# Moving the two empty slots of an attention pipeline from between a layer's graphs to behind the second one, and re-ordering transfers and side work around it

**Profile.** The page is one execution under the profiler, slowest core; times in us unless marked ns, Lnnn a source line. Parts: engine busy times, 40 slices in busy tenths (PEclk is TensorE's granted clock), DMA queues, the critical chain, the costliest instruction groups (busy, mean ns, idle before and its releaser), DMA issues.

```text
span 545.9 us, 7966 instructions; the slowest of 8 cores (539.4 to 545.9 us)
## 1 busy us (share of the span) xinstructions
PE 489.4 (90%) x2856; PEld 398.8 (73%) x2856; DVE 359.3 (66%) x788; ACT 340.3 (62%) x708; POOL 254.0 (47%) x276
## 2 busy tenths in 40 slices
PE   6978885998889999968899989999999989799795
PEld 6755674877667778747788868888787867678685
DVE  3785689668988886886546555553354565968853
ACT  2578766686789985977355454554434435569863
POOL 1486458362855632564426414436343344536340
PEclk9899999999999999998899999999999989999989
DMA  7101100000000000140140000000000020000011
GB/s 192 41 4 56 38 20 20 1 2 1 0 2 0 2 1 2 29 165 0 40 136 0 1 1 1 0 1 0 1 1 1 1 78 0 11 1 1 2 40 39
DMA packets 12679, 12.70 MB, mean 23 GB/s; under 512 B 1632, under 2 KB 10976, under 8 KB 12640
## 3 DMA queue, kind: packets, MB, share of 16 engines
q1 hardware_dynamic: 12640, 12.20, 7.6%
HBM read 11.14 MB, written 1.05 MB: 22 GB/s over the span
## 4 chain that ended last, share of the span: by engine, by line
PE 47%; ACT 23%; DVE 18%; issue 6%; POOL 4%; DMA 1%; SPq 0%; DVEq 0%; POOLq 0%; ACTq 0%
ACT L_probs L688 10%; PE L_front_ps L1597 9%; PE L_scores_ps L1597 7%; PE L_hp_ps L1987 6%; ACT L_pT L703 5%; DVE L_probs L865 4%; PE L_ha_ps L2011 4%; PE L_oT_ps L1168 3%; PE L_scores_ps L1064 3%; DVE L_pT L881 3%; PE L_pT_ps L1147 2%; PE L_scores_ps L1120 2%; PE L_scores_ps L1019 2%; DVE L_normed_x L815 1%; PE L_rows_ps L1064 1%
## 5 line engine op out<-in xcount | busy, mean ns | idle before, releaser
L568 POOL TENSOR_SCALAR L_probs<-L_probs,L_row_recip 128x512 f32<-128x512 f32 x128 | 87.2, 695 | 110.4 <-DVE L_row_recip L874 110.1
L688 ACT ACTIVATE L_probs<-L_probs,L_row_shift 128x512 f32<-128x512 f32 x128 | 91.7, 717 | 47.1 <-DVE L_row_shift L865 47.1
L881 DVE TENSOR_TENSOR L_pT<-L_pT_ps,L_pT 128x512 fp32r<-128x512 f32 x126 | 83.0, 684 | 13.6 <-ACT L_pT L703 12.6
L1147 PE MATMUL L_pT_ps<-ident,L_probs 128*128 128x128 f32 x504 | 71.9, 281 | 20.5 <-DVE L_pT L881 15.3
L1810 POOL TENSOR_TENSOR L_a<-L_a_full,L_a 128x512 fp32r<-128x512 f32 x32 | 41.5, 1301 | 101.5 <-ACT L_a_full L1843 101.4
L865 DVE CUSTOM_DVE_ANT_0 L_probs<-L_scores_ps,L_mask 128x512 f32<-128x512 f32 x128 | 80.8, 684 | 7.6 <-PE L_scores_ps L1120 7.6
L1147 PEld LDWEIGHTS L_pT_ps<-ident,L_probs 128*128 128x128 f32 x504 | 55.5, 142 | 41.1 <-DVE L_pT L881 19.9
L1168 PE MATMUL L_oT_ps<-L_pT,L_v_sb 128*128 128x512 f32 x248 | 73.6, 419 | 3.6 <-ACT L_oT_part L672 3.5
L703 ACT ACTIVATE L_pT<-L_pT_ps 128x512 fp32r<-128x512 f32 x126 | 70.8, 595 | 6.3 <-PE L_pT_ps L1147 5.7
L1840 ACT ACTIVATE L_a<-L_a_full 128x512 fp32r<-128x512 f32 x32 | 20.3, 633 | 61.4 <-DVE L_a_full L1913 61.4
L1120 PE MATMUL L_scores_ps<-L_kT,L_qT 64*128 64x512 f32 x384 | 54.0, 410 | 3.5 <-DVE L_row_shift L865 1.5
(11 more groups left out here) (186 smaller groups left out, 858.9 us busy)
## 6 DMA issues: line engine op xcount, KB each, us to landing
L_first_stage<-L_qkv SPq DMA_DIRECT2D x6, 256.0 KB, 4.9
L_later_stage<-L_qkv SPq DMA_DIRECT2D x12, 128.0 KB, 2.3
res<-x SPq DMA_DIRECT2D x2, 512.0 KB, 8.4
L_w_stage<-L_W_cols SPq DMA_DIRECT2D x2, 512.0 KB, 6.4
L_attn_stage<-L_attn_t SPq DMA_DIRECT2D x4, 256.0 KB, 3.9
L_mix_stage<-L_A_w_t SPq DMA_DIRECT2D x4, 256.0 KB, 4.8
out<-res SPq DMA_DIRECT2D x4, 256.0 KB, 2.2
L_first_stage<-L_Wo SPq DMA_DIRECT2D x2, 256.0 KB, 6.2
```

The lines of the kernel that those rows point to most:

```text
L568: nc.gpsimd.tensor_scalar(part, part, row_recip[:, h % 4, q:q + 1], 1.0, ALU.mult, ALU.mult,).then_inc(probs_ready, 1)
L688: nc.scalar.activation(part, part, ACT.Exp, bias=row_shift[:, h % 4, q:q + 1], scale=-1.0, accum_out=row_sum[:, h % 4, q:q + 1],).then_inc ...
L881: nc.vector.tensor_tensor(pT[LO][:, i % RING], pT_bank(h, t), exact(pT[HI][:, i % RING]), ALU.subtract).then_inc(pT_lo, 1)
L1147: mm = nc.tensor.transpose(pT_bank(h, t)[:, q * P:(q + 1) * P], probs[:, h % 4, q, t * P:(t + 1) * P], ident[:])
```

**Old kernel.**

- Time, three runs: 547.2, 547.8, 564.33 us; median 547.8 us
- The profiled execution: 547.63 us; span of its slowest core 545.9 us
- Spans of the eight cores: 539.4 to 545.9 us
- Busy share: TensorE 90%, VectorE 66%, ScalarE 62%, GpSimd 47%
- Chain that ended last: TensorE 47%, ScalarE 23%, VectorE 18%, issue 6%, GpSimd 4%, DMA 1%

**Computes.**

```python
# layers 0 and 3: masked attention, 4 heads of 64
sim = where(adj, (q @ k.T) * 64**-0.5, -max);  out = softmax(sim) @ v @ Wo + bo
# layer 1: LayerNorm with gamma, beta; 8 heads of 64; mask = adj | eye;  out = softmax(...) @ v @ w_out.T + b_out
# layer 2: gated layer, 4 heads of 256
Wh = h @ W.T + bW;  e = Wh @ attn
A  = tanh(where(adj, e @ Wh.T, 0));  hp = relu(A @ Wh)
ha = concat(hp) @ A_w.T;  hf = h @ fc_w.T
coeff = sigmoid(hf @ g1_w.T + ha @ g2_w.T + gbias)
out = hf * coeff + ha * (1 - coeff)
```

**Modification.**

`EMPTY` goes from (2, 0) to (0, 2): the heads of graph 1 in layer 0 move from slots 6 to 9 to slots 4 to 7, and slots 8 and 9 have no head; layer 1 begins at slot 10 as before. At the start, graph 0's x arrives in four pieces, each with a semaphore; the normalised rows are signalled tile by tile; the order of the transfers is x 0, query and key weights, adjacency 0, x 1, value weights, output weights, adjacency 1; the idle transposes are 32 + 8 + 8 in place of 48. VectorE's low halves of graph 1's `h` move into slot 0. In layer 3, the LayerNorm statistics of graph 1 move into slot 0, its `h` from slot 0 to slot 1, and three groups of 16 idle transposes go. In layer 2, `hf_full` is made on GpSimd from the two halves, not copied on VectorE, and some side work changes its point.

```diff
-    EMPTY = (2, 0)
-    WARM_UP, REFILL = 48, 16
+    EMPTY = (0, 2)
+    WARM_UP, REFILL = (32, 16, 8), 16
...
     if not sources:
-        H_AT[0] = 1
+        H_AT[1] = 1
...
         if n < len(BEFORE):
-            return n % BEFORE_BANKS
+            return n % BEFORE_BANKS if n < 6 or not sources else (0, 3, 2)[n - 6]
...
-            for b in range(BATCHES):
-                sync.dma_start(res[:, b], x[b]).then_inc(x_loaded[b], 16)
-                if b == 0:
-                    stage(sync)
-                sync.dma_start(adj_sb[:, b], adj[b]).then_inc(common.adj_loaded[b], 16)
+            for q in range(RT):
+                sync.dma_start(res[:, 0, q], x[0][:, q]).then_inc(x_loaded[q], 16)
+            stage(sync, QK)
+            sync.dma_start(adj_sb[:, 0], adj[0]).then_inc(common.adj_loaded[0], 16)
+            sync.dma_start(res[:, 1], x[1]).then_inc(x_loaded[RT], 16)
+            stage(sync, V)
+            stage(sync, W_OUT)
+            sync.dma_start(adj_sb[:, 1], adj[1]).then_inc(common.adj_loaded[1], 16)
...
             for q in range(RT):
+                if sources and n == 0:
+                    dve.wait_ge(x_loaded[q], 16)
                 step = nc.vector.bn_stats(stats[:, q], rows_[:, q])
...
-                step = nc.vector.tensor_scalar(normed_x[:, q], ..., ALU.subtract, ALU.mult)
-            step.then_inc(normed_done, 1)
+                nc.vector.tensor_scalar(normed_x[:, q], ..., ALU.subtract, ALU.mult).then_inc(normed_done, 1)
...
@@ VectorE's slot @@
             if s in H_AT and sources:
                 norm_last(H_AT[s])
+            if s == 0 and sources:
+                for chunk in BEFORE[7:]:
+                    front(chunk)
+            if s == 0 and before:
+                norm_first(1)
...
@@ front_hT on TensorE @@
-                pe.wait_ge(normed_done, n + 1)
+                pe.wait_ge(normed_done, RT * n + 1)
             for q in range(RT):
+                if part == 0 and q > 0:
+                    pe.wait_ge(normed_done, RT * n + q + 1)
...
@@ TensorE's first transpose, and first product with values @@
-                    pe.wait_ge(front_read, len(BEFORE))
+                    pe.wait_ge(front_read, through("v", 0, 0))
...
+                else:
+                    pe.wait_ge(front_read, len(BEFORE))
...
@@ TensorE's slot @@
-            if s == 1 and before:
-                keep_busy(oT_ps, REFILL)
...
                 before.rows_added(pe, BATCHES - 1)
-                keep_busy(oT_ps, REFILL)
             for chunk in early_chunks(s) + late_chunks(s):
-                if s == 0 and before and chunk[0] == "h" and chunk[2] == 0:
-                    keep_busy(oT_ps, REFILL)
                 front(chunk, s)
...
@@ TensorE's start @@
-                keep_busy(rows_ps, WARM_UP)
+                keep_busy(rows_ps, WARM_UP[0])
+                pe.wait_ge(x_loaded[0], 16)
+                keep_busy(rows_ps, WARM_UP[1])
+                pe.wait_ge(rstd_done, 1)
+                keep_busy(rows_ps, WARM_UP[2])
...
@@ layer 2, side_work @@
-                at[2] += [("gate", 1, b - 1)]
+                at[2] = [("gate", 1, b - 1)] + at[2]
...
-                    at[3] += [("hf", 1, 0)]
-                at[3] += [("h", 0, b + 1), ("h", 1, b + 1)]
-                at[3] += [("back", 0, b - 1)]
+                    at[1] += [("hf", 1, 0)]
+                at[1] += [("h", 0, b + 1)]
+                at[4] += [("h", 1, b + 1), ("back", 0, b - 1)]
...
@@ layer 2, hf on VectorE, and on GpSimd @@
-            nc.vector.tensor_tensor(hf[LO][:, part], bank, exact(hf[HI][:, part]), ALU.subtract)
-            nc.vector.tensor_copy(hf_full[:, part], bank).then_inc(front_read, 1)
+            nc.vector.tensor_tensor(hf[LO][:, part], bank, exact(hf[HI][:, part]), ALU.subtract).then_inc(front_read, 1)
...
+                    nc.gpsimd.tensor_tensor(hf_full[:, part], exact(hf[HI][:, part]), exact(hf[LO][:, part]),
+                                            ALU.add).then_inc(hf_whole, 1)
```

More of the change, by code:

```diff
@@ L71, in split_weights, with stage @@
     staged_in, hi_made, lo_made = sems
-    def stage(sync):
+    def stage(sync, only=None):
         for n, (moves, _, _, _) in enumerate(loads):
-            for to, source in moves:
+            for to, source in moves if only in (None, n) else ():
                 sync.dma_start(to, source).then_inc(staged_in[n], 16)
@@ L304, in attention_layers @@
     weights_lo = [sem(f"weights_lo{n}") for n in range(3)]
-    x_loaded = [sem(f"x_loaded{i}") for i in range(BATCHES)]
+    x_loaded = [sem(f"x_loaded{i}") for i in range(RT + 1)]
     stored = sem("stored")
@@ L556, in residual @@
             else:
-                pool.wait_ge(normed_done, n + 1)
+                pool.wait_ge(normed_done, RT * (n + 1))
             nc.gpsimd.tensor_tensor(
@@ L589, in slot @@
                 residual(BATCH_OF[now // 2])
+            if s == 0 and before:
+                reciprocal_root(1)
             if ahead is not None:
                 normalise(ahead // 2, ahead % 2, 1)
+            if s == 0 and before:
+                first_mask(1)
             if s in NORM_AT:
@@ L610, in begin @@
                 reciprocal_root(0)
-                for n in range(BATCHES):
-                    first_mask(n)
+            else:
+                first_mask(0)
         def rest(follow):
@@ L625, in rest @@
                 first_mask(1)
-            if before:
-                reciprocal_root(1)
             for s in range(LAST):
@@ L787, in norm_first @@
                 dve.wait_ge(front_read, through("y", n - BATCHES, 1))
+            elif sources and n > 0:
+                dve.wait_ge(x_loaded[RT], 16)
             elif sources:
-                dve.wait_ge(x_loaded[n], 16)
+                pass
             else:
@@ L814, in norm_last @@
             for q in range(RT):
-                step = nc.vector.tensor_scalar(normed_x[:, q], rows_[:, q], mean_var[own_norm(n)][:, q, 0:1],
-                                               rstd[:, q:q + 1], ALU.subtract, ALU.mult)
-            step.then_inc(normed_done, 1)
+                nc.vector.tensor_scalar(normed_x[:, q], rows_[:, q], mean_var[own_norm(n)][:, q, 0:1],
+                                        rstd[:, q:q + 1], ALU.subtract, ALU.mult).then_inc(normed_done, 1)
         def front(chunk):
@@ L898, in slot @@
                 next_masks()
+            if s == 0 and sources:
+                recip(0, 1, 1)
             if done is not None:
@@ L955, in begin @@
                     front(chunk)
-                norm_first(1)
             else:
@@ L979, in rest @@
                 begin(4)
-                recip(0, 1, 1)
                 for chunk in BEFORE[6:7]:
-                    front(chunk)
-                for chunk in BEFORE[7:]:
                     front(chunk)
@@ L1379, in gated_layer @@
     ha_whole = sem("ha_whole")
+    hf_whole = sem("hf_whole")
     ha_lo = sem("ha_lo")
@@ L1460, in side_work @@
         if n == -1:
-            at = [[], [], [("g", 0, 1), ("g", 1, 1)], []]
+            at = [[], [], [("g", 0, 1), ("g", 1, 1)], [], []]
         else:
             at = [[("w", 0, n + 2)], [("w", 1, n + 2)], [("t", 0, n + 2), ("t", 1, n + 2)],
-                  [("g", 0, n + 2), ("g", 1, n + 2)]]
+                  [("g", 0, n + 2), ("g", 1, n + 2)], []]
             if s == 0:
                 at[1] += [("gate", 0, b - 1)]
-                at[2] += [("gate", 1, b - 1)]
+                at[2] = [("gate", 1, b - 1)] + at[2]
             elif s == 1:
@@ L1773, in main @@
         DVE_EARLY = {(H - 1, 0): -1, (H - 1, 3): 0, (H, 0): 1, (H, 2): 3, (H + 1, 0): 2, (H + 1, 1): 4, (H + 2, 1): 5}
-        POOL_EARLY = {(H - 1, 0): 0}
+        POOL_EARLY = {(H - 1, 0): 0, (H, 0): 1}
         @block.sync
@@ L1788, in side @@
                 kind, part, to = c
-                if kind == "gate":
+                if kind == "hf":
+                    if to > 0:
+                        pool.wait_ge(opened, to * CT)
+                    pool.wait_ge(front_read, NUMBER[c] + 1)
+                    nc.gpsimd.tensor_tensor(hf_full[:, part], exact(hf[HI][:, part]), exact(hf[LO][:, part]),
+                                            ALU.add).then_inc(hf_whole, 1)
+                elif kind == "gate":
                     pool.wait_ge(front_act, acted(c))
                     pool.wait_ge(ha_whole, to * CT + part + 1)
+                    pool.wait_ge(hf_whole, to * CT + part + 1)
                     nc.gpsimd.tensor_tensor(hf_full[:, part], hf_full[:, part], ha_full[:, part],
@@ L1826, in slot @@
                         follow.pool(pool, POOL_EARLY[n, t])
+                for c in work[RT]:
+                    side(c)
             before.values_done(pool)
@@ L1865, in slot @@
                         tanhs(n + 1, t)
+                    for c in work[RT] if t == RT - 1 else ():
+                        act_side(act, c)
                     if (n, t) in ACT_EARLY:
@@ L1937, in slot @@
```

(4 more changed lines are left out.)

**Effect.** Faster: a run takes 1.7% less time than it did.

The changed kernel takes 538.06 us (median of four runs, 537.11 to 539.78) beside 547.5 us for the kernel before on the same chip: ratio 0.9834, 95% interval 0.9802 to 0.9867, so 9.1 us less (547.5 x 0.0166). The ratio leaves out the one execution of the kernel before that took 564.33 us, in a slower state that some executions of such programs show.

What follows compares the result with a forecast made beforehand. No single engine was taken as the bound: hand-overs between engines in layer 0, TensorE's queue order at layer 3's start. Terms 1.5 + 1.0 + 0 + 0.7 + 4.6 = 7.8 us, 547.8 to 540.0 us; range 533.5 to 547 us.

Steps and rivals of the forecast that it cites:

- The start: Kernel start: graph 0's statistics and part of normalisation overlap x's arrival in pieces; 1.5 us less of about 2 us.
- The read of graph 1's h: Layer 0's first probability transposes: the low-half read moves behind them, cutting their 2.15 us wait; 1.0 us less.
- The empty slots: Layer 0 into layer 1: some 3 us of slack moves to layer 1's LayerNorm, keys and queries; counted zero.
- the forecast's own opposite case: Slots 8 and 9 stretch 3 us each, layer 3 loses its 4.6 us, clock falls: about 562 us; over 2% slower 0.05.
- Layer 2: Layer 2: the 0.68 us copy of hf_full leaves VectorE on the chain; 0.7 us less.
- Layer 3: Layer 3's start: 5.25 us of idle transposes leave the chain, VectorE takes some back; 4.6 us less.

**Why the sum held and most of its terms did not.**

The kernel became 9.1 us faster, 7.8 us were forecast. The direction and the range held, but none of the five terms had its size, and that the sum came this close is luck: three terms were too small, one too large, and one had a cost put at nothing. With each part of the change timed by itself, the account is (each single figure is known to about 1 us, and parts timed alone need not add up):

| part | forecast | measured |
|---|---|---|
| first transfers in pieces, tile-by-tile signals | -1.5 | -4.7, alone |
| later read of graph 1's h | -1.0 | -2.3 as what is left of the sum; about 1.8 in the traces |
| empty slots moved | 0 | +3.1, by undoing it |
| layer 2 | -0.7 | -3.1, alone |
| layer 3 | -4.6 | -2.1, alone |

**The main cause** of the 9.1 us is the new first transfers with the tile-by-tile signals: with them alone the kernel takes 542.46 us for 547.08. The order of layer 2's side work comes next: with it alone the kernel takes 543.48 us for 547.08. Moving the empty slots, the change in the title, works against both.

**The start, 1.5 us forecast.** The reason given was overlap: statistics and transposes of graph 0 would run while its x arrives. The step that failed is the size of this term, which was read from one core and from the first microseconds alone. On cores with an early x the first scores came hardly sooner (17.2 us before, 17.0 us with the new transfers). What was missed is three things. First, the cores differ: with the whole x as one transfer, four of eight had it about 2 to 3 us later than the rest. On three of them, the slowest core among them, TensorE was done with its idle transposes and stood still (3.2 us to 11.7 us on the slowest core), its granted clock was then 0.50 from 12 to 16 us, and they read their first scores at 21.2 to 22.1 us; with the new transfers the latest core read them at 19.1 us. The Trainium skill says in "TensorE: Matmul & The Clock Gate", section "What's actually happening", that a gate before the array passes half of the clock pulses when the array has not been busy of late; the trace agrees, with 0.84 us busy of 4 and then 0.50. Second, from the first slot to the end of layer 1 seven of eight cores took 1.4 us less, probably by the tile-by-tile signals. Third, around layer 2 fewer cores had a fall of the clock, which is worth 1.5 us on the mean core; why is open. The start itself is 1.6 of the 4.1 us by which the mean core's span fell. The split of the idle transposes is not shown to matter: with 48 of them at once the changed kernel had a ratio of 0.9864 to the kernel before, where it had 0.9834 (0.9802 to 0.9867).

**The read of graph 1's h, 1.0 us forecast.** The mechanism was right and the term mis-sized. VectorE's read of the low half of graph 1's `h` now comes behind its masks, TensorE's wait of 2.15 us at the first probability transposes fell to 0.61 us, and the stretch from the first scores to the first slot's shrank from 10.5 to 8.0 us on every core. Some of this comes back behind it: from the first scores to layer 1's first ones, an undisturbed core took 80.5 us with the new transfers alone and 78.7 us in the changed kernel with the empty slots put back, 1.8 us less. The forecast took away more than half of the wait for masks and exponentials coming next, which was too much.

**The empty slots, zero forecast.** The step that failed is that slack is neutral wherever it stands. With the slots put back the kernel took 534.89 us, 3.1 us less by the ratios. The move costs in two places. In the first slot it brings forward graph 1's products with the key weights, and TensorE waits 2.70 us there, on every core, for that same low half of `h`; with the slots put back no core has this wait. Around the new empty slots layer 1 waits for its own input with little beside it: TensorE's longest wait there, for copies by ScalarE that stand behind the high half of layer 1's `h`, is 3.73 us in place of 1.6. On the three cores whose clock fell least, twice between 70 and 105 us, waiting and clock together cost 1.8 us. On the other five the clock also fell once at 31 to 33 us and three times between 70 and 105 us (a mean of 0.84 for 72 to 104 us, 0.89 on the three, where putting the slots back gave 0.95 to 1.00), and they lost 4.3 to 5.7 us. At the lower clock six products behind that wait take 2.76 us in place of 1.53. How much of this is the clock alone was not separated. This was the forecast's own opposite case (layer 1's first scores exposed), on a smaller scale; the 562 us given for it do not follow from its terms, since twice 3 us and 4.6 us on 547.8 us make 558.4.

**Layer 2, 0.7 us forecast.** The step that failed took the 0.68 us of one copy, `hf_full`, as the term. The cost was what this copy and its neighbours made TensorE wait for. In the old order the side products (`g`, `hf` and the next graph's `h`) shared two PSUM banks back to back, and TensorE waited 0.76 us for VectorE's low half of `gT` and 1.57 us for the copy. With only the order changed, and the copy still on VectorE, the stage fell from 157.4 to 154.0 us, and with the copy moved too to 152.7. But the move of the copy gave nothing in the end: 543.87 us with it and 543.48 without. As additions on GpSimd the two last halves of `hf_full` (2.5 us) stand ahead of the reciprocal root that layer 3's first LayerNorm needs; the root ended 7.3 to 8.3 us behind layer 2's last adjacency product in place of 4.8, and layer 3's first scores came 26.1 us behind that product in place of 24.1. In the changed kernel the root ends at 7.3 us, but the low half of layer 3's weights ends later still, at 7.6 to 8.9 us in place of 6.5 on most cores before. Part of it is their transfer: the second piece took 4.1 to 5.4 us to land, in place of 3.0 on most cores. Why it takes longer there is open.

**Layer 3, 4.6 us forecast.** The step that failed is that idle transposes in the chain are time to be had. With layer 3's part alone the stretch that had held them went from 31.9 to 32.1 us, since TensorE now waited for VectorE, which was busy 3.96 of 4 us, and on seven of eight cores the clock fell there. On the one core where it did not, 1.4 us came back, of 5.25 us of idle transposes. In the changed kernel five of eight cores kept their clock there and took 30.4 us, so this part may be worth more in it than alone. The 2.1 us that the part did bring alone came from ahead of them, and the forecast had no term for it: GpSimd's mask conversions had run beside VectorE's normalisation, which took 2.83 us with them and 1.38 us without them; TensorE started sooner, and no core had the fall of the clock at 440 to 445 us that six of eight had before. The Trainium skill, "SBUF — State Buffer", section "Who interferes with whom", says that a `tensor_scalar` of VectorE can enter a mode that uses the ports it shares with GpSimd, and that the later of the two then waits. The trace agrees: of the four single instructions two took 1.14 and 1.13 us beside the conversions, and all four took about 0.41 us without them.

**What to carry to other kernels.**

Where the time is that of the slowest core, read every core before pricing the start: a late transfer on some of them, followed by a pause of TensorE and a lower clock, put their first scores 4 to 5 us behind the earliest here, and showed on the page of one core as nothing but a wait for x. A signal per tile in place of one per group can be worth as much as the start it was made for (1.4 us here), as every later layer that shares the code gets it. Put slack where the next work doesn't depend on what is still being computed, and price an order change by the waits at shared banks and not by the length of the instruction that moves. Before work moves to an engine with time to spare, look at what stands behind it in that engine's queue: here it was the reciprocal root of the next layer. Taking filler work out of a chain gives back only what the next engine is not busy with anyway; see first what that engine is doing, and whether the clock falls without the filler.

**What the hardware did that was not expected.**

Falls of the granted clock to 1.2 GHz come at the same few places of a kernel (in the changed one before layer 1 at 84 and 94 us, or at about 75, 88 and 98 us), but not at all of them on every core of one and the same execution: the changed kernel had spans from 528.1 us at a mean clock of 0.987 to 538.1 us at 0.970, while all eight cores took 152.7 us in layer 2, where the clock stayed up. A change at the start can alter how many cores have a fall 240 us later: seven of eight before, one of eight with the new first transfers. With only the order of layer 2's side work changed, two cores had a granted clock of 0.81 for 15 us, which is neither level. VectorE's normalisation of the same 128x256 tile took 0.41 us alone and up to 1.37 us beside GpSimd.
